# Keys as products of high and low parts, all later statistics on ScalarE, and another order in the first image

### Which function is being tuned?

```python
def _L0_conv_ref(x, w_qkv, w_out, b_out):      # 4 heads of 32
    qkv = jnp.einsum('bchw,oc->bohw', x, w_qkv)
    qkv = qkv.reshape(b, 3, HEADS, DIM_HEAD, n)
    q, k, v = (qkv[:, 0], qkv[:, 1], qkv[:, 2])
    k = jax.nn.softmax(k, axis=-1)
    context = jnp.einsum('bhdn,bhen->bhde', k, v)
    out = jnp.einsum('bhde,bhdn->bhen', context, q)
    out = out.reshape(b, HIDDEN, h, w)
    return jnp.einsum('bchw,oc->bohw', out, w_out) + b_out[None, :, None, None]

# _gn: group norm with 32 groups of 4 channels, over the pixels of an image
x = x + _L0_conv_ref(_gn(x), L0_conv_w_qkv, L0_conv_w_out, L0_conv_b_out)
x = x + _L1_conv_ref(_gn(x), L1_conv_weight)   # 3x3, padding 1
```

### What does the change do?

For images 1 to 7 the key product becomes three products: ScalarE rounds the block to `fp32r` (`key_high`), VectorE subtracts to get the low part (`key_low`), and the weights get the same two parts once an image. Image 0 keeps its float32 keys. The statistics of images 2 to 7 are all taken on ScalarE. In image 0 the first transposes of block 0 stand ahead of the key of block 1, `split` is cut into a high and a low event, the statistics of image 1 come earlier, the moments, mean and variance events move, the first tile's work moves to later blocks and into image 1, and four weight loads move to another queue with a wait of their own. In the last image's part, the event `root` moves within a unit.

```diff
-FIRST_TILE = {6: [("differences", 0)], 7: [("far", 0), ("outer", 0)], 8: [("weighted", 0), ("high", 0, 0)],
-              9: [("near", 0), ("low", 0, 0)], 10: [("ends", 0), ("load_tile", 2), ("high", 0, 1)],
-              11: [("low", 0, 1), ("high", 0, 2)], 12: [("low", 0, 2)]}
+FIRST_TILE = {(0, 6): [("differences", 0)], (0, 7): [("outer", 0)], (0, 12): [("far", 0)], (0, 13): [("weighted", 0)],
+              (0, 14): [("near", 0)], (0, 15): [("ends", 0), ("load_tile", 2)],
+              (1, 0): [("high", 0, 0), ("low", 0, 0)], (1, 1): [("high", 0, 1), ("low", 0, 1)],
+              (1, 2): [("high", 0, 2), ("low", 0, 2)]}
+
+FIRST_STATS = (2, 2, 1, 2, 1, 2, 1, 2, 1, 1, 1, 0, 0, 0, 0, 0)
...
 def stat_events(q, b):
-    i, j = (q + 1, b + 4) if b < 12 else (q + 2, b - 12)
-    return [("stat", i, j), ("load_stat", BLOCKS * (i - 1) + j + 2)] if i < IMAGES else []
+    i, at = (q + 1, (b + 4,)) if b < 12 else (q + 2, (b - 12,))
+    if q == 1 and b < 4:
+        at = (2 * b, 2 * b + 1)
+    return [event for j in at for event in (("stat", i, j), ("load_stat", BLOCKS * (i - 1) + j + 2))] if i < IMAGES else []
...
     for b in range(BLOCKS):
-        out += [("key", b + 1), ("turn", b, 0), ("max", b + 1), ("evict", b, 0), ("exp", b + 1)]
+        out += {12: [("mean", 1), ("deviation", 1)], 13: [("variance", 1), ("eps", 1)]}.get(b, [])
+        out += [("key", b + 1), ("turn", b, 0)] if b else [("turn", b, 0), ("key", b + 1)]
+        out += [("max", b + 1), ("evict", b, 0), ("exp", b + 1)]
         out += [("gram", b - 1), ("add_gram", b - 1)] if b else [("add_cov", 0, 0)]
+        out += [("scale_key", 1)] if b == 14 else []
+        out += [("moments", 1)] if b == 11 else []
+        out += [("split_low", b - 1)] if b > HEAD_BLOCKS else []
         out += [("turn", b, 1), ("evict", b, 1)]
-        out += [] if b < HEAD_BLOCKS else [("split", b)]
+        out += [] if b < HEAD_BLOCKS else [("split_high", b)]
...
-        out += {12: [("mean", 1), ("deviation", 1)], 13: [("variance", 1), ("eps", 1)], 14: [("scale_key", 1)]}.get(b, [])
...
-        for _ in range(0 if b > 11 else 2 if b % 3 == 2 else 1):
+        for _ in range(FIRST_STATS[b]):
...
-        out += [("moments", 1)] if b == 11 else []
-        out += [("pivot", 2)] if b == 12 else []
-        out += stat_events(0, b) if b > 11 else []
-        out += FIRST_TILE.get(b, [])
-    return out + [("gram", BLOCKS - 1), ("add_gram", BLOCKS - 1), ("fold", 0, 0)]
+        out += FIRST_TILE.get((0, b), [])
+        out += [("key_high", BLOCKS), ("key_low", BLOCKS)] if b == 14 else [("key_high", BLOCKS + 1), ("key_low", BLOCKS + 1)] if b == 15 else []
+    out += [("gram", BLOCKS - 1), ("add_gram", BLOCKS - 1), ("split_low", BLOCKS - 1), ("fold", 0, 0), ("pivot", 2)]
+    return out
...
         out += [("evict", s, 0)]
+        out += [("key_high", s + 2)] if s + 2 < ALL_BLOCKS else []
...
         out += [("gram", s)]
+        out += [("key_low", s + 2)] if s + 2 < ALL_BLOCKS else []
         out += [("exp", s + 1)] if s + 1 < ALL_BLOCKS else []
         out += [("root", p)] if chained and b == LAG - 1 else []
-        out += [("add_gram", s), ("split", s)]
+        out += [("split_high", s), ("add_gram", s), ("split_low", s)]
...
+                if s >= BLOCKS:
+                    pe.wait_ge(key_lo_ready, s - BLOCKS + 1)
                 for h in range(2):
-                    last = pe.matmul(key_ps[:, h * HALF:(h + 1) * HALF], wk_now[:, :],
-                                     x_ring[:, s % RING, h * HALF:(h + 1) * HALF], start=True, stop=True)
+                    half = slice(h * HALF, (h + 1) * HALF)
+                    if s < BLOCKS:
+                        last = pe.matmul(key_ps[:, half], wk_now[:, :], x_ring[:, s % RING, half], start=True, stop=True)
+                    else:
+                        last = three(key_ps[:, half], wk_hi[:, :], wk_lo[:, :], key_hi[:, half], key_lo[:, half], True, True)
...
+            def key_high(s):
+                act.wait_ge(ring_loaded[s % RING], 16 * (s // RING + 1))
+                act.wait_ge(key_done, s)
+                act.activation(key_hi[:, :], x_ring[:, s % RING, :], ACT.Identity).then_inc(key_hi_ready, 1)
...
+            def key_low(s):
+                dve.wait_ge(key_hi_ready, s - BLOCKS + 1)
+                dve.wait_ge(key_done, s)
+                dve.tensor_tensor(key_lo[:, :], x_ring[:, s % RING, :], key_hi[:, :].bitcast(f32), ALU.subtract).then_inc(key_lo_ready, 1)
...
-                        if at[0] > 1 and at[1] % 2 == 0:
+                        if at[0] > 1:
                             statistics(*at)
```

More of the change, by code:

```diff
@@ L182, in step_events @@
             chain(n)
-            out.extend(unit_events(next(units)))
-            out += [("root", p)] if n == 7 else []
+            beside = unit_events(next(units))
+            if n == 7:
+                beside.insert(beside.index(("outer", beside[0][1] // UNITS + 1)), ("root", p))
+            out.extend(beside)
         out += compose_events(p, (0, 1, 2)) + compose_events(p, (3, 4, 5))
@@ L236, in step_events @@
         out += stat_events(q, b)
+        out += FIRST_TILE.get((q, b), [])
     return out
@@ L280, in build @@
         stage = sb("stage", [CH, 2, QUADS, 4, WIDTH])
+        key_hi = sb("key_hi", [CH, BLOCK], f32r)
+        key_lo = sb("key_lo", [CH, BLOCK], f32r)
         e_block = sb("e_block", [CH, 2, BLOCK])
@@ L293, in build @@
         wk_now = sb("wk_now", [CH, CH])
+        wk_hi = sb("wk_hi", [CH, CH], f32r)
+        wk_lo = sb("wk_lo", [CH, CH], f32r)
         wv_sb = sb("wv_sb", [CH, CH])
@@ L313, in build @@
         x_stats = sb("x_stats", [CH, HALVES * 6])
[L314 to L318, removed]
+        x_sums = sb("x_sums", [CH, 2, BLOCKS])
         totals = sb("totals", [CH, 2])
@@ L358, in build @@
         conv_weights_loaded = sem("conv_weights_loaded")
+        chain_weights_loaded = sem("chain_weights_loaded")
         constants_set = sem("constants_set")
@@ L381, in build @@
         rstd_ready = sem("rstd_ready")
+        wk_now_ready = sem("wk_now_ready")
+        wk_hi_ready = sem("wk_hi_ready")
         wk_ready = sem("wk_ready")
+        key_hi_ready = sem("key_hi_ready")
+        key_lo_ready = sem("key_lo_ready")
         key_done = sem("key_done")
@@ L537, in _ @@
                 sp.dma_start(taps_of(n), src).then_inc(conv_weights_loaded, 16)
+            for dst, src in ((mask, head_mask), (wv_sb, w_value), (wq_sb, w_query), (wo_sb, w_out)):
+                sp.dma_start(dst[:, :], src).then_inc(chain_weights_loaded, 16)
             for n in range(2):
@@ L669, in gram_product @@
                     pe.wait_ge(tap_sums_ready, q)
-                if q + 1 < IMAGES and b == (13 if q else 12):
+                if q + 1 < IMAGES and b == (13 if q else 11):
                     pe.wait_ge(dev_ready, q + 2)
-                if q == 0 and b == 13:
+                if q == 0 and b == 12:
                     pe.wait_ge(var_eps_ready, 2)
@@ L710, in chain @@
                 pe.wait_ge(chain_in, CHAIN * p + n + 1)
+                if p == 0 and n == 1:
+                    pe.wait_ge(chain_weights_loaded, 16 * 4)
                 if p + 1 == IMAGES:
@@ L762, in step @@
                         pe.wait_ge(moments_ready, at[0] + 1)
-                        pe.wait_ge(gram_added, BLOCKS * (at[0] - 1) + (12 if at[0] == 1 else 13))
-                        pe.wait_ge(cov_added, moments_before(at[0] - 1, 12))
+                        pe.wait_ge(gram_added, BLOCKS * (at[0] - 1) + (11 if at[0] == 1 else 13))
+                        pe.wait_ge(cov_added, moments_before(at[0] - 1, 10 if at[0] == 1 else 12))
                         column(MEAN, gmat[:, :], moments[:, 0:1]).then_inc(mean_done, 1)
@@ L767, in step @@
                         pe.wait_ge(var_in_ready, at[0] + 1)
-                        pe.wait_ge(gram_added, BLOCKS * (at[0] - 1) + (13 if at[0] == 1 else 14))
-                        pe.wait_ge(cov_added, moments_before(at[0] - 1, 13))
+                        pe.wait_ge(gram_added, BLOCKS * (at[0] - 1) + (12 if at[0] == 1 else 14))
+                        pe.wait_ge(cov_added, moments_before(at[0] - 1, 12 if at[0] == 1 else 13))
                         column(VAR, gmat[:, :], var_in[:, :]).then_inc(var_done, 1)
@@ L796, in _ @@
             head_moments(HEAD_BLOCKS - 1)
-            pe.wait_ge(weights_loaded, 16 * 7)
+            pe.wait_ge(weights_loaded, 16 * 3)
             pe.wait_ge(constants_set, CONSTANTS)
@@ L809, in _ @@
             act.dma_start(ident[:, :], identity).then_inc(ident_loaded, 16)
-            for dst, src in ((gmat, group_mean), (b_sb, b_out), (wk_raw, w_key), (mask, head_mask), (wv_sb, w_value),
-                             (wq_sb, w_query), (wo_sb, w_out)):
+            for dst, src in ((gmat, group_mean), (b_sb, b_out), (wk_raw, w_key)):
                 act.dma_start(dst[:, :], src).then_inc(weights_loaded, 16)
@@ L854, in part_high @@
```

(36 more changed lines are left out.)

### What did one profiled run look like?

One profiled execution on the slowest core, in us unless ns is written; L12 is line 12 of the kernel. 1 busy time (PEld: TensorE's weight loads), 2 busy tenths in 40 slices (PEclk: granted clock), 3 DMA queues, 4 the chain that ended last, 5 costly groups with the idle time before them and its releaser, 6 DMA issues.

```text
span 1768.7 us, 26600 instructions
## 1 busy us (share of the span) xinstructions
PE 1724.0 (97%) x9632; PEld 1391.3 (79%) x9632; DVE 1439.6 (81%) x2212; ACT 1060.6 (60%) x1752; POOL 80.7 (5%) x93
## 2 busy tenths in 40 slices
PE   7978999999999999999999999999999999999998
PEld 6756778888888888888888888888888788888665
DVE  5764688988888888888888888898888887878897
ACT  2655576666666666666666666666666556554332
POOL 1000000000000000000000000010000000000000
PEclk9988999999999999999999999999999999999999
DMA  7643366674676666576567657667466545555586
GB/s 291 214 158 103 101 213 202 199 241 151 215 244 196 187 218 203 195 224 208 182 220 221 210 180 222 202 198 233 161 209 217 176 141 175 173 159 150 168 242 167
DMA packets 68718, 343.55 MB, mean 194 GB/s; under 512 B 7664, under 2 KB 12016, under 8 KB 44272
## 3 DMA queue, kind: packets, MB, share of 16 engines
q1 hardware_dynamic: 58368, 275.34, 43.0%
q0 software_dynamic: 9072, 66.06, 18.5%
q10 hardware_dynamic: 1152, 0.46, 0.1%
HBM read 207.62 MB, written 133.17 MB: 193 GB/s over the span
## 4 chain that ended last, share of the span: by engine, by line
PE 92%; DVE 5%; ACT 1%; issue 1%; DMA 1%; SPq 0%; POOL 0%; DVEq 0%; ACTq 0%; POOLq 0%
PE conv_ps L577 15%; PE conv_ps L579 14%; PE conv_ps L578 14%; PE wide_ps L639 12%; PE gram_ps L678 12%; PE gram_ps L702 7%; PE wide_ps L648 6%; PE wide_ps L655 6%; PE conv_ps L625 2%; PE gram_ps L707 1%; DMA x_tile<-in_x 1%; PE conv_ps L591 1%; DVE e_block L1041 1%; DVE x_stats L975 1%; PE conv_ps L594 1%
## 5 line engine op out<-in xcount | busy, mean ns | idle before, releaser
L577 PE MATMUL conv_ps<-win_hi,wc_hi 128*128 128x512 f32 x1104 | 494.0, 447 | 0.0
L579 PE MATMUL conv_ps<-win_hi,wc_lo 128*128 128x512 f32 x1104 | 441.7, 400 | 0.0
L578 PE MATMUL conv_ps<-win_lo,wc_hi 128*128 128x512 f32 x1104 | 440.7, 399 | 0.0
L844 ACT ACTIVATE xt<-wide_ps 128x512 f32<-128x512 f32 x256 | 152.8, 597 | 450.5 <-PE wide_ps L648 449.1
L639 PE MATMUL wide_ps<-x_ring,wk_now 128*128 128x512 f32 x512 | 249.9, 612 | 14.2 <-ACT e_block L827 9.9
L678 PEld LDWEIGHTS gram_ps<-xt,et 128*128 128x128 f32 x2048 | 247.3, 191 | 13.9 <-issue 3.5
L577 PEld LDWEIGHTS conv_ps<-win_hi,wc_hi 128*128 128x128 f32 x1104 | 208.9, 189 | 57.1 <-issue 20.6
L578 PEld LDWEIGHTS conv_ps<-win_lo,wc_hi 128*128 128x128 f32 x1104 | 209.2, 190 | 56.0 <-issue 18.9
L678 PE MATMUL gram_ps<-xt,et 128*128 128x129 f32 x2048 | 250.1, 274 | 2.6 <-ACT et L847 1.5
L579 PEld LDWEIGHTS conv_ps<-win_hi,wc_lo 128*128 128x128 f32 x1104 | 208.6, 189 | 53.3
L872 ACT ACTIVATE win_hi<-points 128x1024 fp32r<-128x1024 f32 x184 | 196.3, 1067 | 86.3 <-DVE points L1187 77.5
(11 more groups left out here) (172 smaller groups left out, 2085.0 us busy)
## 6 DMA issues: line engine op xcount, KB each, us to landing
x_ring<-in_x SPq DMA_DIRECT2D x128, 512.0 KB, 9.1
out<-far_sum SPq DMA_DIRECT2D x63, 1024.0 KB, 6.2
out<-stage POOLq DMA_DIRECT2D x63, 1024.0 KB, 11.9
x_pair<-in_x SPq DMA_DIRECT2D x114, 512.0 KB, 5.7
x_tile<-in_x SPq DMA_DIRECT2D x48, 1152.0 KB, 5.4
x_tile<-in_x SPq DMA_DIRECT2D x16, 1088.0 KB, 5.0
x_tile<-in_x SPq DMA_DIRECT2D x4, 512.0 KB, 13.1
points<-in_x SPq DMA_DIRECT2D x3, 512.0 KB, 9.9
```

The costliest lines, as they stand in the source:

```text
L577: pe.matmul(ps_out, w_hi, m_hi, start=start, stop=False)
L578: pe.matmul(ps_out, w_hi, m_lo, start=False, stop=False)
L579: return pe.matmul(ps_out, w_lo, m_hi, start=False, stop=stop)
L844: act.activation(xt[:, s % 2, SUB * h:SUB * (h + 1), 1:GRAM], xt_ps.rearrange("n (s c) -> n s c", c=CH), ACT.Identity).then_inc(xt_ready, 1)
```

### What were the times without the change?

| | |
|---|---|
| median time | 1766.8 us |
| the profiled execution's own time | 1770.51 us |
| its span in the profile | 1768.7 us |
| PE busy | 1724.0 us (97%) |
| PE weight loads busy | 1391.3 us (79%) |
| DVE busy | 1439.6 us (81%) |
| ACT busy | 1060.6 us (60%) |
| chain that ended last | PE 92%, DVE 5%, ACT 1% |
| PE waiting before the key product, whole run | 14.2 us, 9.9 of it for the exponential |
| one block's statistics on ACT (L862, L865, each with a read of the sum) | 1.14 + 0.19 + 1.06 + 0.19 us |
| one block's statistics on DVE (L975, x2) | 1.36 us |

### What did the forecast say?

From image 1 on TensorE was taken to bound the kernel. Key saving, give-back and image 0 gain summed as 1766.8 - 36 + 5 - 4 = 1732 us, range 1718 to 1753.

### Faster or slower?

The edit saved 1.0% of the run time.

The changed kernel takes 1748.3 us (median of 4 runs, 1748.0 to 1748.9); the ratio to the kernel before is 0.9895, 95% interval [0.9878, 0.9912]. It is faster by 18.5 us, where 34.8 us were forecast. The profiled execution took 1748.37 us, with a span of 1746.6 us.

The account below looks back on a forecast made before the run.

Parts of the forecast that it names:

- the key products save 0.32 us a block on TensorE: Images 1 to 7: three products take 1.40 us a block instead of 1.72, saving 36 us over 112 blocks.
- 5 us are given back: Images 1 to 7: late evictions or late low parts stop TensorE despite room on VectorE (91%) and ScalarE; 5 us, estimated.
- all statistics on ScalarE, 86% busy, fit: ScalarE takes the odd blocks' statistics, 1.29 us a block on average, and works 10.6 us of a 12.3 us block.
- image 0 gives 4 us: Moving the first tile's work out of image 0's key, maximum and exponential loop saves 4 of TensorE's 14 idle us.
- The forecast other side: Late rounding, subtraction, key chain: TensorE waits 0.5 us in 112 blocks, 56 us against 36 saved, about 1785 us; slower: 0.06.

### Why the time fell inside the range, though the forecast reasons mostly failed

**The main cause.** The kernel got faster, from 1766.8 to 1748.3 us, because of the new order of events in image 0, and not because of the split keys. The new order alone, with float32 keys and the statistics of before, took 1743.8 us (ratio 0.9855 [0.9840, 0.9870]); the whole change has 0.9895 [0.9878, 0.9912]. What it removes is a stop in VectorE's list: in the second half of image 0, VectorE stood for ScalarE's rounding, 23.0 us in seven blocks, before the subtraction for the moments product, with statistics, the first tile's work and the next running maximum behind it, and the exponential and TensorE's next key waited for that maximum. One move is enough for most of it: with only this subtraction put one block later, in the kernel before, the time fell from 1770.2 to 1748.1 us, ratio 0.9879 [0.9860, 0.9897]. But the moves overlap. With the rest of the order and the subtraction in its old place the kernel took 1753.0 us, so the move is worth 9.1 us on top of the rest, and the rest 17.2 us without it: the wait was still there, 20.7 us in seven blocks, with less work behind it. The split keys and the moved statistics together, put on top of the order, cost about 5 us: the spans of the traces are 1741.4 and 1746.6 us.

**Step: the key products save 0.32 us a block on TensorE.** The mechanism held and the size nearly: 0.29 us, 0.57 in a pair of blocks of 25.2 us. The 1.72 us that the step took for a float32 key, up to the start of a small product of the chain, is also what its four records come to, 0.43 us from one start to the next. Beside the convolution the next product's record starts 1.32 us after the key, 0.03 us behind the start of the key's last record, and is then 0.80 us long in place of 0.40. Counted from the transposes ahead of the key to the second convolution product, the whole is 2.39 us before and 2.07 us after. With VectorE's low part cut to 32 columns in blocks 0 to 3 of each image, images 2 to 7 gave 27.2 us, 0.29 in each of 95 blocks.

**Step: 5 us are given back, so 31 us net come from the keys.** This is the step that failed. Net, the split keys gave nothing: alone on the kernel before they took 1774.4 us against 1768.7 us, 0.26% slower. The estimate came from the average load of VectorE, 91% of a block, and from that average it looked as if there were room. But the room is not where it is needed. In the first four blocks of an image, while the small products that fold one image into the convolution's weights go to and fro between TensorE and VectorE, VectorE works through its list in order, and the subtraction, 1.22 us, stands ahead of the answers to these products. TensorE, with a fixed order too, waits 2 us an image for them, and in two images of the profiled run its granted clock was 0.50 (1.2 GHz) for 3 us behind such a wait. With the subtraction cut short in these four blocks the kernel took 1728.1 us, 20 us less, and TensorE had no wait from 300 to 1570 us. The Trainium skill (PSUM — Partial Sum Buffer, Engine vs sequencer instructions) calls the queues of ScalarE and VectorE strict FIFO, first in, first out; the trace of the kernel before agrees, in that nothing of VectorE's list ran during its wait of 3.41 us for the rounding, and the statistics followed only behind it.

**The give-back at the start.** A second part of the same failed step: the first split keys of image 1 stand at the end of image 0, where TensorE waited 3.5 us for a low part and then ran at the granted clock 0.50. With float32 keys in the first four blocks of image 1 the kernel took 1740.2 us, 8.1 us less than the changed one.

**Step: all statistics on ScalarE, 86% busy, fit.** This held from image 2 on, not in image 1. With the odd blocks' statistics back on VectorE the kernel took 1750.8 us (0.9892), no difference that can be told from the change: 5.6 us lost in images 2 to 7, 3.9 us gained in image 1. There the change puts two blocks of statistics into each of the first four blocks, where the step had counted one each, and once TensorE waited 3.9 us for the eviction behind them.

**Step: image 0 gives 4 us.** Far too low, by a factor of six: the order alone gave 24.9 us; image 0 went from 119.6 to 92.8 us, and image 1 gave 3.8 us back. The step named the loop of key, maximum and exponential and the wait on VectorE rightly, but took the loop as given and the first tile's work as the main thing in its way. In the old order that work did cost time, since it stood behind VectorE's wait: in one block, with the wait unchanged at 3.4 us, the loop took 8.8 us with 1.2 us of it and 7.7 us without. Once the subtraction is moved it costs nothing: with the first tile's work put back the kernel took 1742.4 against 1743.8 us. What lay in the loop as well was VectorE's wait for ScalarE, 23.0 us in 7 blocks, which can be read from VectorE's waits in the kernel before; only TensorE's idle time was looked at, and its waits name only the last link, the exponential. A third part was not in the step at all: TensorE ran at the granted clock 0.50 for 23.9 us of the later half of image 0, and did not there with float32 keys and the new order, whether the subtraction was moved or not. From TensorE's busy time in these stretches that is worth at most about 9 us, an estimate; the clock was not tested by itself.

**The forecast other side.** The strongest way to a slower kernel, split keys that make TensorE wait 0.5 us a block, was half right: the waits came only beside the chain and at the first boundary, not in every block, and with the lower clock behind them and the statistics of image 1 they ate the keys' saving. That the time fell inside the range was luck. Two large errors of opposite sign, about 36 us too many for keys and statistics (31 forecast, 5 lost) and 21 too few for the order (4 forecast, 25 measured), left the sum 16 us off and inside the range.

### What carries over to other kernels?

When every engine walks a fixed list, look at the waits of the engines beside the bottleneck, not at their average load: an instruction that waits for a neighbour's fresh result delays everything behind it, and here moving it one step later took nothing away and gave 22 us. The length of such a wait is not its price: here 20.7 us of waiting cost far less than 23.0, once less work stood behind it. Adding 1.2 us to an engine with 9% idle time is free only where nobody waits for that engine's next answer; check the stage with the back-and-forth, not the plain stage. When a change bundles a rewrite with a reordering, time each alone: here the rewrite, which looks like the point of the change, loses, and the order pays.

### What did the runs show of the hardware that was not expected?

A float32 product of 512 columns leaves two records of 0.59 us, 0.43 us apart. The four records of a key, two such products, thus stand for 1.72 us, and a small float32 product behind them starts 1.72 us after the key in every case between images 2 and 7. An `fp32r` product of the convolution starts after 1.32 us with a record of 0.80 us that overlaps the key's last one, so this distance understates the key. Three `fp32r` products of the same 512 columns start 0.23 us apart, but for the first (0.32 us). Also, the granted clock fell to 0.50 beside the chain in two images of the changed kernel (at about 602 and 1227 us), at 1.7 us each; with the low part cut short no image had the longer block. In image 0 of the kernel before, it was 0.50 for 23.9 us in three stretches, each around a wait of TensorE.
